# An attention and feed-forward layer: sixteen projection units ahead of the row maxima, eight in halves among the first group's steps, and constant rows of ones written on the chip

### What is the reference?

```python
# x: (1, 4096, 256) f32, 16 heads of 16
def attn(x, W_attn, b_attn, W_proj, b_proj):
    q, k, v = split(x @ W_attn + b_attn)                 # each to (16 heads, 4096, 16)
    att = q @ k.T / sqrt(16)
    att = att + slope[h] * (tril(j - i)) + causal mask   # slope[h] = 0.5 ** (h + 1)
    y = softmax(att) @ v
    return y @ W_proj + b_proj
def ffn(x):                                              # 256 -> 1024 -> 1024 -> 1024 -> 256
    h = silu(x @ w1.T * s1) * (x @ w2.T * s2)
    h = gelu(h @ h1.T * hs1); h = gelu(h @ h2.T * hs2)
    return h @ w3.T * s3
x = layernorm(x + attn(x)); out = layernorm(x + ffn(x))
```

### What does the change do?

Sixteen units run at the start instead of eight, in another order (near tiles' v units alternate with their qk units of the later groups). 24 units follow between ring entries, spread evenly. The last eight qk units, of the later groups for the four far tiles, go in two halves each into every eighth step of the first group from step 10 on; each half takes one PSUM bank in turn with the scores. x of tile 0 is loaded before the weights, the far tiles of x one by one later. The four constant rows of ones per half in Ks are no longer loaded: DVE copies ones into Ks from Vs, and SP waits for that before the remaining two rows are loaded, now laid out in DRAM as they are in Ks. The v homes go from two to three. The last tile's second normalisation runs in two halves.

```diff
-UNIT_EVERY = 4
-UNITS_FIRST = 8
+UNITS_FIRST = 16
+V_SLOTS = 3
+VARIES = 2
+LATE_FIRST, LATE_EVERY, LATE_PART = 10, 8, 2
...
-    units = [("qk", t, m) for t in near for m in (0, 2)] + [("v", t, half) for t in near for half in range(2)] + [
-        ("qk", t, m) for t in far for m in (0, 2)] + [("v", t, half) for t in far for half in range(2)] + [
-        ("qk", t, m) for t in range(NT) for m in (1, 3)]
+    units = []
+    for tiles in (near, far):
+        units += [("qk", t, m) for t in tiles for m in (0, 2)]
+        units += [unit for t in tiles for half in range(2)
+                  for unit in (("v", t, half), ("qk", t, 1 + 2 * half))[:2 if t in near else 1]]
+    UNITS = len(units)
+    late_tiles = (NT - 2, NT - 1) + tuple(far[:-2])
+    units += [("qk", t, m) for t in late_tiles for m in (1, 3)]
...
-    unit_after = {UNIT_EVERY * (i - UNITS_FIRST + 1) - 1: i for i in range(UNITS_FIRST, UNITS)}
+    pair_ends = [r for r in ring_at[0][0] if ring[r][0] == "unit" and ring[r][1][4] == 1]
+    unit_after = {pair_ends[(j + 1) * len(pair_ends) // (UNITS - UNITS_FIRST) - 1]: UNITS_FIRST + j
+                  for j in range(UNITS - UNITS_FIRST)}
...
         def load_k_constants(queue, p, loaded):
-            rows = dram["alibi_k_rows"].rearrange("r (n t) -> r n t", t=TB)
             for at in (0, HALF):
-                for slot in range(2):
-                    queue.dma_start(Ks[at:at + ALIBI, p, :, slot].bitcast(F32), rows).then_inc(loaded, DMA)
-                    queue.dma_start(Ks[at + QK_ROWS:at + ROWS, p, :, slot].bitcast(F32), rows[2:4]).then_inc(loaded, DMA)
+                queue.dma_start(Ks[at:at + VARIES, p].bitcast(F32).rearrange("p n s t -> p (n s t)"), dram["alibi_k_rows"]
+                                ).then_inc(loaded, DMA)
...
+            sp.dma_start(x_at[0], x_src[0]).then_inc(x_loaded[0], DMA)
             for k in range(KC):
                 sp.dma_start(w_qkv[k], dram["w_attn"][k * P:(k + 1) * P]).then_inc(w_loaded, DMA)
-            sp.dma_start(x_at[0], x_src[0]).then_inc(x_loaded[0], DMA)
...
             sp.wait_ge(alibi_k_copied, DMA)
+            sp.wait_ge(k_ones_ready, 4)
             load_k_constants(sp, 0, shared.const_loaded)
...
-            for i, (kind, t, which) in enumerate(units):
+            for i, (kind, t, which) in enumerate(units[:UNITS]):
                 store_unit(i)
-                if (kind, t, which) == ("qk", 1, 2):
-                    for later in far:
-                        sp.dma_start(x_at[later], x_src[later]).then_inc(x_loaded[later], DMA)
+                if kind == "v" and which == 1 and t in near:
+                    sp.dma_start(x_at[far[t]], x_src[far[t]]).then_inc(x_loaded[far[t]], DMA)
...
+            def late_unit(l):
+                _, t, which = units[UNITS + l // LATE_PART]
+                cols = slice(l % LATE_PART * (TB // LATE_PART), (l % LATE_PART + 1) * (TB // LATE_PART))
+                if t in late_tiles[2:]:
+                    pe.wait_ge(x_loaded[t], 2 * DMA)
+                take_bank(late_item[l])
+                for k in range(KC):
+                    mm = nc.tensor.matmul(psum[:, bank[late_item[l]], 0:TB // LATE_PART], w_qkv[k][:, which * P:(which + 1) * P],
+                                          late_x[t][:, k, cols], start=k == 0, stop=k == KC - 1)
+                mm.then_inc(late_done, 1)
...
                     if n >= LAG:
                         weigh(n - LAG)
+                    if n in late_at:
+                        late_unit(late_at[n])
                     score(n, 3)
...
+            act.wait_ge(x_loaded[0], DMA)
             act.dma_start(dram["alibi_k_rows"], dram["alibi_k"]).then_inc(alibi_k_copied, DMA)
...
+            def read_late(l):
...
+                nc.scalar.activation(full[:, p % 2, cols], src, ACT.Identity, bias=bias, scale=scale)
+                nc.scalar.activation(parts[p % PART_SLOTS][:, 0, cols].bitcast(F32R), src, ACT.Identity,
+                                     bias=bias, scale=scale).then_inc(exp_done, 1)
...
+            dve.wait_ge(v_ones_ready, 2 * V_SLOTS + 1)
+            for p in range(2):
+                for n in range(0, NT, NT // 2):
+                    nc.vector.tensor_copy(Ks[:, p, n:n + NT // 2].rearrange("p n s t -> p (n s t)"),
+                                          Vs.rearrange("p n h x -> p (n h x)")).then_inc(k_ones_ready, 1)
...
             pool.wait_ge(bias_loaded, 2 * DMA)
-            pool.wait_ge(v_ones_ready, 3)
             for i in range(UNITS_FIRST):
+                if i == number["v", 0, 0]:
+                    pool.wait_ge(v_ones_ready, 2 * V_SLOTS + 1)
+                    pool.wait_ge(k_ones_ready, 4)
                 finish_unit(i)
...
+            def last_halves(t, n):
...
+                for b in range(BANKS):
+                    half = slice(2 * b, 2 * b + 2)
...
+                    dve.wait_ge(rstd_ready, n + 2 + b)
```

More of the change, by code:

```diff
@@ L48, with plan @@
 BEYOND_F32R = 0xFFF
-UNIT_EVERY = 4
-UNITS_FIRST = 8
+UNITS_FIRST = 16
 PART_SLOTS = 6
-CONST_DMAS = 3 + 2 * 2 + 2 * 2 * 2
+V_SLOTS = 3
+CONST_DMAS = 3 + 2 + 2
+VARIES = 2
+LATE_FIRST, LATE_EVERY, LATE_PART = 10, 8, 2
 EARLY_DMAS = 5
-def plan(NT, SUB, G):
+def plan(NT, SUB, G, LATE):
     LEAD = 4
@@ L112, in plan @@
     alone = 4 * max(n for n, ranges in enumerate(ring_at) if any(len(q) for q in ranges)) + 4
-    bank, before = [], []
[L114 to L118, removed]
-        else:
[L120 to L124, removed]
+    late_at = {LATE_FIRST + LATE_EVERY * l: l for l in range(LATE)}
+    item, late_item, items = [], [], 0
+    for n in range(len(steps)):
+        for j in range(4):
+            if j == 3 and n in late_at:
+                late_item.append(items)
+                items += 1
+            item.append(items)
+            items += 1
+    alone = item[alone]
+    bank, before = [], []
+    for i in range(items):
+        if i < alone + RINGS + SLOTS:
+            before.append(i - SLOTS if i < alone else i - RINGS - SLOTS)
+            bank.append(RINGS + i % SLOTS if i < alone else (len(ring) - alone + i) % RINGS if i < alone + RINGS
+                        else RINGS + (i - RINGS) % SLOTS)
+        else:
+            before.append(i - RINGS - SLOTS)
+            bank.append(bank[before[i]])
+    for i in range(alone, alone + RINGS):
+        before[i] = None
+    assert max(late_at) < first_step[NT] and not any(n % 2 for n in late_at)
+    return steps, first_step, ring, ring_at, bank, before, item, late_at, late_item
 def attention(nc, dram, T, C, H, F, shared):
@@ L137, in attention @@
     assert NT % 2 == 0 and D == HEAD and KC == 2
-    steps, first_step, ring, ring_at, bank, before = plan(NT, SUB, G)
+    LATE = LATE_PART * NT
+    steps, first_step, ring, ring_at, bank, before, item, late_at, late_item = plan(NT, SUB, G, LATE)
     NSTEP, NRING, NTB = len(steps), len(ring), G * NT
@@ L144, in attention @@
     near, far = range(NT // 2), range(NT // 2, NT)
-    units = [("qk", t, m) for t in near for m in (0, 2)] + [("v", t, half) for t in near for half in range(2)] + [
-        ("qk", t, m) for t in far for m in (0, 2)] + [("v", t, half) for t in far for half in range(2)] + [
-        ("qk", t, m) for t in range(NT) for m in (1, 3)]
+    units = []
[6 more added lines that the diff above has]
+    units += [("qk", t, m) for t in late_tiles for m in (1, 3)]
+    assert LATE == LATE_PART * (len(units) - UNITS)
     number = {unit: i for i, unit in enumerate(units)}
@@ L152, in attention @@
         counts[kind] += 1
-    UNITS = len(units)
-    unit_after = {UNIT_EVERY * (i - UNITS_FIRST + 1) - 1: i for i in range(UNITS_FIRST, UNITS)}
-    units_last = [i for r, i in unit_after.items() if r >= len(ring_at[0][0])]
+    pair_ends = [r for r in ring_at[0][0] if ring[r][0] == "unit" and ring[r][1][4] == 1]
+    unit_after = {pair_ends[(j + 1) * len(pair_ends) // (UNITS - UNITS_FIRST) - 1]: UNITS_FIRST + j
+                  for j in range(UNITS - UNITS_FIRST)}
+    assert len(unit_after) == UNITS - UNITS_FIRST
     with ExitStack() as ctx:
@@ L177, in attention @@
         w_stage = sb("w_stage", [P, 2, F], F32)
-        v_more = sb("v_more", [P, 2 * TB], F32)
+        v_more = sb("v_more", [P, 2, TB], F32)
         x_at = [probs[:, 2 * t:2 * t + 2] for t in range(PSLOTS // 2)] + [
@@ L185, in attention @@
         b_v, b_qk, b_qk_scaled = shared.w_proj[:, 0], shared.scales[:, 0, 0:4], shared.scales[:, 1, 0:4]
-        v_homes = [acc[:].rearrange("p b t -> p (b t)"), v_more[:]]
-        v_sb = [home.rearrange("p (s h x d) -> p s h x d", s=2, x=2, d=D) for home in v_homes]
+        v_homes = [[home[:, half] for half in range(2)] for home in (acc, v_more)] + [
+            [shared.b_proj[:].rearrange("p a c -> p (a c)"), shared.s5[:].rearrange("p a c -> p (a c)")]]
+        v_sb = [[home.rearrange("p (h x d) -> p h x d", x=2, d=D) for home in homes] for homes in v_homes]
```

(163 more changed lines are left out.)

### Where does the old version spend its time?

One profiled execution on the slowest core, in us unless ns is written; L12 is line 12 of the kernel. 1 busy time (PEld: TensorE's weight loads), 2 busy tenths in 40 slices (PEclk: granted clock), 3 DMA queues, 4 the chain that ended last, 5 costly groups with the idle time before them and its releaser, 6 DMA issues. The chain is left out here.

```text
span 2322.5 us, 36647 instructions
## 1 busy us (share of the span) xinstructions
PE 2248.2 (97%) x13794; PEld 1253.7 (54%) x13794; DVE 1702.7 (73%) x2841; ACT 1450.5 (62%) x2833; POOL 227.1 (10%) x381
## 2 busy tenths in 40 slices
PE   5999999999999999999999999997999999999998
PEld 3544444444444444444444444433888888888886
DVE  2878999997899998999998899963543643643632
ACT  2247888777788786788877788885443443443442
POOL 2541000101100001010011100010000000000000
PEclk8998999998999998999998999998999999999999
DMA  7753000008100012000013100033000100100000
GB/s 232 212 190 94 13 13 13 19 29 254 39 20 20 10 42 57 27 26 20 15 46 126 60 6 6 6 96 111 30 10 27 36 9 27 36 9 27 9 10 10
DMA packets 73330, 118.55 MB, mean 51 GB/s; under 512 B 11520, under 2 KB 36864, under 8 KB 72976
## 3 DMA queue, kind: packets, MB, share of 16 engines
q1 hardware_dynamic: 63696, 103.20, 14.2%
q10 hardware_dynamic: 7440, 12.85, 1.8%
q0 software_dynamic: 2048, 0.56, 0.1%
HBM read 80.37 MB, written 48.30 MB: 55 GB/s over the span
## 5 line engine op out<-in xcount | busy, mean ns | idle before, releaser
L592 DVE TENSOR_REDUCE chunk_max<-psum 128x1 f32<-128x512 f32 (+3 forms) x2176 | 1313.7, 668 | 184.0 <-PE psum L412 96.1
L564 ACT ACTIVATE probs<-psum 128x512 f32<-128x512 f32 (+3 forms) x2304 | 1114.9, 597 | 304.4 <-PE psum L434 298.4
L434 PE MATMUL psum<-Qs,Ks 54*128 54x512 f32 (+3 forms) x2304 | 829.4, 451 | 3.7 <-ACT w_early L530 1.4
L409 PE MATMUL psum<-Ks,Qs 52*128 52x512 f32 (+3 forms) x2304 | 755.4, 425 | 21.8 <-DMA Ks<-parts_dram 20.1
L434 PEld LDWEIGHTS psum<-Qs,Ks 54*128 54x128 f32 x2304 | 381.5, 190 | 589.3 <-ACT probs L564 545.4
L454 PE MATMUL y_psum<-probs,Vs 128*32 128x512 f32 (+3 forms) x4608 | 591.0, 586 | 12.0 <-POOL probs L648 10.2
L409 PEld LDWEIGHTS psum<-Ks,Qs 52*128 52x128 f32 x2304 | 377.3, 190 | 88.8 <-DVE chunk_max L592 48.8
L908 PE MATMUL hid_psum<-hid_hi,Ks 128*128 128x512 f32 x1024 | 406.5, 397 | 0.0
L908 PE MATMUL hid_psum<-hid_lo,Ks 128*128 128x512 f32 x1024 | 404.5, 395 | 0.0
L1068 DVE TENSOR_TENSOR hid_lo<-full_f,hid_hi 128x512 fp32r<-128x512 f32 x192 | 134.8, 702 | 270.9 <-ACT hid_hi L988 269.8
L986 ACT ACTIVATE full_f<-hid_psum,scales 128x512 f32<-128x512 f32 x128 | 88.2, 689 | 311.6 <-PE hid_psum L908 287.1
(11 more groups left out here) (83 smaller groups left out, 1105.6 us busy)
## 6 DMA issues: line engine op xcount, KB each, us to landing
parts_dram<-w_early SPq DMA_DIRECT2D x32, 512.0 KB, 3.2
Ks<-parts_dram SPq DMA_DIRECT2D x192, 64.0 KB, 2.7
Qs<-parts_dram SPq DMA_DIRECT2D x144, 64.0 KB
yT_dram<-acc ACTq DMA_DIRECT2D x32, 256.0 KB, 2.6
Ks<-ffn_w_copy_dram SPq DMA_DIRECT2D x16, 512.0 KB, 11.8
Vs<-v_ones_dram SPq DMA_DIRECT2D x24, 256.0 KB, 2.9
yT<-yT_dram SPq DMA_DIRECT2D x32, 128.0 KB
sums<-yT_dram SPq DMA_DIRECT2D x32, 128.0 KB
```

Of the source, the lines that this page charges most:

```text
L409: mm = nc.tensor.matmul(psum[:, r % RINGS, at:at + w], Qs[rows, tb, slot, u * P:(u + 1) * P], Ks[rows, g % 2, c, slot, 0:w], start=True, s ...
L434: nc.tensor.matmul(psum[:, bank[e], 0:TB - skip], Ks[rows, g % 2, s // SUB, slot, (s % SUB) * P:(s % SUB + 1) * P], Qs[rows, tb, slot, ski ...
L564: nc.scalar.activation(probs[:, e % PSLOTS, 0:TB - skip], psum[:, bank[e], 0:TB - skip], ACT.Exp).then_inc(exp_done, 1)
L592: nc.vector.reduce_max(chunk_max[:, tb, half, slots[0]:slots[-1] + 1, u, c], psum[:, r % RINGS].rearrange("p (s k) -> p s k", s=len(slots) ...
```

### What were the times without the change?

| what | before |
|---|---|
| time, median of 3 runs | 2324.53 us |
| the profiled execution: its time / its span | 2324.27 us / 2322.5 us |
| busy: PE, DVE, ACT, POOL | 2248.2, 1702.7, 1450.5, 227.1 us |
| granted TensorE clock, mean | 0.97 |
| DMA, mean over the span | 51 GB/s |

### What was predicted before the run?

The front was taken as bound first by a wait for K, then by PE, with DVE next. Front -14 us plus late halves +5 us gave -9 us, 2315 us, range 2304 to 2326.

### Faster or slower?

Run time went up by 1.3%.

The change makes the kernel slower: 2350.06 us median (four runs, 2342.91 to 2359.28) against 2322.11 us (four runs, 2314.38 to 2325.49), a ratio of 1.0129, 95% interval 1.0094 to 1.0164. The profiled executions have spans of 2347.3 and 2322.5 us, 24.8 us apart.

What follows compares the result with a forecast made beforehand.

Steps and rivals of the forecast that it cites:

- the late halves: In the first group's steps: each adds 0.96 us of PE, part hidden in PE slack; cost 5 of 15.3 us.
- The counter-case in the prediction: Start and first group's steps: stores held up 10 us, late halves cost 15 us, front gains only 4; 2335 us.
- The front: Before the first step: eight units move into PE's wait for K, eight leave for later; ends 14 us earlier.
- The stretch of ring entries ahead of the first step: Between start and first step: PE falls to 85 us, so DVE limits, its 94.61 us rounded up to 100.
- The start: First ring entry: stores wait for DVE's copies until about 24 us, sixteen units need some 32; near 45 us.
- the halved last tile: At the kernel's end: second half runs behind the first's wait for POOL, a 1.38 us operation merely splits; no gain.

### Why was the prediction wrong?

The prediction was 2315 us, 9 us faster; the kernel became 1.29% slower, 2350.06 against 2322.11 us.

**The main cause: work was moved from a place where PE's time was no longer what counted to one where all of it counts.** Eight projection units went as sixteen halves into the steps of the first group, and lengthened those steps from 369.5 to 394.2 us. With these eight units alone put back into the stretch ahead of the first step, between the ring entries (PE's score blocks, of which DVE takes the maxima), the steps took 365.4 us and the kernel 2314.19 us, 0.9981 of the time before. The other parts of the change together come out near zero.

**The term that failed most: the late halves were put at 5 us, and cost 24.3 us.** The prediction noted that PE was busy 199.51 of 200 us in these steps and DVE 186.50, and reasoned that PE might have slack that the record hides. It had none that could be used. A half takes PE 1.06 us, 16.9 us for the sixteen, and all of it is added; it costs 1.5 us, not 0.96. The trace shows what goes with the rest: ACT gets no score while PE works on the half, idles 1.25 us, reads the half twice, and then a score of the next step waits 0.34 us for its bank, 4.5 us in the sum of all such waits. No run separates ACT's two reads from PE's work, and the last 3 us of the 24.3 stay unassigned. The counter-case in the prediction had the halves paid in full, 15 us, and even that was 9 us short, since it priced PE's work only.

The Trainium skill, in "Perfetto Trace Analysis", section "Identifying the Most-Contended Engine", warns that busy time of matmuls is a poor measure of distance to the roofline, and has one look at weight loads instead, beside the share of peak arithmetic. Here weight loads were busy 87.48 of 200 us in these steps of the kernel before, less than half. The trace shows that this was no room for more work: PE ran its matmuls back to back in a fixed order, and what was put in came out at the end. Distance to the roofline and room for an insertion are two questions.

**The front: predicted to end 14 us earlier, it ended 4.4 us later.** Two terms failed. (By the prediction's own terms, 45 + 100 us, the end would have come 15 us ahead of the 160 us of before; nothing hangs on that.)

- The stretch of ring entries ahead of the first step was put at 100 us, since DVE's 94.61 us there would become the limit; it took 114.6 us. That DVE sets the pace was right: with the reductions of blocks off the diagonal shortened to a quarter of their columns, which leaves out part of the keys, DVE's work fell from 93.15 to 51.22 us and the stretch to 92.7 us, in one run with the same units. What was mis-sized is DVE's idle time, 21 us instead of 5. DVE idled about half a microsecond at most of the units; as I read the trace, each unit of 1.9 us uses up the lead that the ring's four banks give. And the granted clock fell in places, to a mean of 0.96 over the stretch: a unit at 85.35 us took PE 88.96 - 85.35 = 3.6 us instead of 1.9, and DVE idled 2.04 us at it. The clock is not the whole of it: with the late units back in the stretch, at a granted clock of 1.00, DVE still idled 110.5 - 93.78 = 16.7 us. The stretch took 117.1, 110.5 and 114.6 us with 40, 32 and 24 units, the clock differing: from 32 to 24 the units taken out brought nothing any more.
- The start was put near 45 us and came at 50.6 us. The cause named was stores that wait for the copied ones. The copies were shorter than the estimate, 9.96 us for four instead of about 14, and the first store left at 20.05 us, not 24. What was left out is the way from there: ACT did no work for 10.26 us, until that store had landed and Q's loads were issued, and PE idled 8.74 us behind it in the middle of its sixteen units. With SP's wait for the ones moved behind four stores, ACT's longest wait between its units was 2.4 us and the start came at 44.0 us. The other part is the sixteen units themselves: with eight ahead instead, and the late halves kept, the start came at 39.9 us, the first step 12 us earlier than with sixteen, and the kernel took 2338.26 us.

On the copies, the Trainium skill, "VectorE: DVE Perf Modes", section "Mode 2×_2P — use both read ports for one tensor", says that an fp32 copy from SBUF to SBUF can pass two elements per cycle. The trace agrees in direction: 9.96 / 4 = 2.49 us per copy of 4096 elements, less than the 3.47 us of the fill of the same size from which I estimated it; no run here shows how many elements pass per cycle.

**What was right.** That taking units out of the stretch would leave DVE as what paces it; and that the halved last tile gains little: from the last matmul's start to the end of the span are 2322.5 - 2311.78 = 10.7 us before and 2347.3 - 2337.62 = 9.7 us after, 1 us where none was forecast. DVE begins the second half at 2340.46 us, behind the first half's wait for POOL, as the prediction had it.

What stays open is why the clock falls to half in the middle of some stretches and not of others. Equal work differs by several us with it: with 24 units the stretch took 119.4 us at a mean granted clock of 0.91 when SP waited for the ones later (its first 6.1 us, behind an idle PE, ran at 0.51), and 114.6 us at 0.96 in the kernel after. And of the 4.3 us that the kernel after regains behind the first group most lie where the kernel before was granted a clock of 0.74 (580 to 600 us) and the kernel after, 25 us later, 1.00.

### What carries over to other kernels?

Taking work off an engine pays only as far as the next engine's work plus the idle time between the two: measure both ahead, and stop where the two balance; here the stretch took 117.1 us with 40 units, 110.5 with 32 and 114.6 with 24. Before work is moved into a running loop, price it there by what the loop's own chain does to it: here an insertion of 1.06 us into an engine that ran back to back cost 1.5 us, its full time and more, with waits at the engine that reads its result. Idle time at the start is not worth filling if the work that fills it delays what the idle engine was waiting for: the wait on ACT that held up no unit of PE with eight ahead left PE idle for 8.74 us with sixteen.

### What did the runs show of the hardware?

The granted clock of TensorE fell in the middle of a stretch in which PE was busy 101.61 of 114.6 us and waited for a PSUM bank again and again. PE of the kernel after, by time:

```profile
85.35 1.98 PE L413 MATMUL psum<-probs,yT 128*128 128x512 f32 x2
87.12 1.91 PE L413 MATMUL psum<-probs,sums 128*128 128x512 f32 x2
88.96 0.73 PE L444 MATMUL psum<-Ks,Qs 52*128 52x512 f32 x4
90.23 1.10 PE L444 MATMUL psum<-Ks,Qs 52*128 52x512 f32 x2 [0.54 <-DVE chunk_max L667]
91.26 1.12 PE L413 MATMUL psum<-probs,yT 128*128 128x512 f32 x2
92.22 1.02 PE L413 MATMUL psum<-probs,sums 128*128 128x512 f32 x2
```

The pair of matmuls at 87.12 us took 1.91 us, that at 92.22 us 1.02 us: the levels of 1.2 and 2.4 GHz, with a mean of 0.66 granted from 85 to 90 us and 1.00 in the five microseconds on either side. Over the whole stretch the mean was 0.96 in the kernel after and 0.91 when the ones were awaited later; in both PE waited for a bank of the ring 19 times, 8.3 us in all. It was 1.00 when the late units stood in the stretch or the reductions were shorter, with 8 waits of 3.1 us and 9 of 2.4 us in all. Where PE idled for K ahead of the ring, the first six microseconds ran at half clock and count in the mean: 0.58 before, 0.51 with the ones awaited later, and 0.50 with eight units ahead, whose 0.97 comes mostly from there. The Trainium skill, "TensorE: Matmul & The Clock Gate", section "A second HAM failure mode: psum-queue depth-cycling", describes a kernel whose PE idles briefly between groups of matmuls while PSUM banks cycle, and whose clock swings between its two levels. This trace agrees in that the clock fell, to 0.66 from 85 to 90 us, in a stretch with 19 such waits; but 8 of them left it at 1.00 in another, and no run here was made to isolate the cause.
